# Slots computed in the turn of the choice, scatters in five portions, and Gelu evaluated twice on ScalarE

**Profile.** One profiled execution on the slowest core, in us unless ns is written; L12 is line 12 of the kernel. 1 busy time (PEld: TensorE's weight loads), 2 busy tenths in 40 slices (PEclk: granted clock), 3 DMA queues, 4 the chain that ended last, 5 costly groups with the idle time before them and its releaser, 6 DMA issues. The chain is left out here.

```text
span 1886.0 us, 38458 instructions
## 1 busy us (share of the span) xinstructions
PE 1597.9 (85%) x10427; PEld 1304.1 (69%) x10427; DVE 1482.8 (79%) x3399; ACT 1238.0 (66%) x2362; POOL 890.6 (47%) x652
## 2 busy tenths in 40 slices
PE   5754299999999993656499999999999999698988
PEld 3332299999999992545367777777777777487877
DVE  4785388888888883655399999999999999477785
ACT  2576166666666661444399999999999999223231
POOL 2257300000000004565488998989899987123232
PEclk9786599999999996877699999999999999799999
DMA  2545567666766654776798888888888886112110
GB/s 61 206 158 190 197 207 228 218 210 223 231 222 213 217 176 132 234 231 213 215 281 270 262 269 258 269 260 266 268 259 270 259 260 191 48 34 58 42 45 23
DMA packets 290433, 371.37 MB, mean 197 GB/s; under 512 B 66773, under 2 KB 176278, under 8 KB 289878
## 3 DMA queue, kind: packets, MB, share of 16 engines
q1 hardware_dynamic: 283990, 353.95, 60.3%
q0 software_dynamic: 6400, 16.92, 2.7%
HBM read 301.76 MB, written 69.03 MB: 197 GB/s over the span
## 5 line engine op out<-in xcount | busy, mean ns | idle before, releaser
L1882 ACT ACTIVATE att_probs<-att_negated,att_neg_max 128x512 f32<-128x512 f32 x512 | 373.1, 729 | 24.9 <-DVE att_neg_max L1929 24.9
L1938 DVE TENSOR_TENSOR att_pT_lo<-att_pT_bank,att_pT_hi 128x512 fp32r<-128x512 f32 x512 | 351.2, 686 | 0.4 <-ACT att_pT_hi L1890 0.3
L1426 POOL DMA_INDIRECT qkv_e_row<-scratch_e_rows,qkv_slots x64 | 64.4, 1007 | 554.0 <-DMA qkv_slots<-scratch_slots 537.3
L1836 PE MATMUL att_pT_bank<-kept_ident,att_probs 128*128 128x128 f32 x2048 | 307.8, 273 | 0.0
L1890 ACT CAST att_pT_hi<-att_pT_bank 128x512 fp32r<-128x512 f32 x512 | 296.1, 579 | 7.0 <-PE att_pT_bank L1836 1.4
L1836 PEld LDWEIGHTS att_pT_bank<-kept_ident,att_probs 128*128 128x128 f32 x2048 | 256.4, 141 | 43.7 <-issue 0.7
L1827 PE MATMUL att_score_bank<-att_qk 128*128 128x512 f32 x512 | 241.5, 472 | 25.2 <-DMA att_qk<-scratch_qk_rows 22.4
L1235 ACT ACTIVATE moe_hid<-moe_up_bank,moe_b 128x256 f32<-128x256 f32 x312 | 131.1, 471 | 173.8 <-PE moe_up_bank L1193 163.7
L1848 PE MATMUL att_mix_bank<-att_pT_hi,att_v 128*33 128x512 f32 x512 | 222.9, 435 | 1.1 <-ACT att_mixed L1896 1.1
L1848 PE MATMUL att_mix_bank<-att_pT_lo,att_v 128*33 128x512 f32 x512 | 202.5, 396 | 0.0
L1207 PE MATMUL moe_down_bank<-moe_w_hi,moe_hid_hi 128*128 128x256 f32 x624 | 182.3, 292 | 11.2 <-DVE moe_hid_lo L1272 11.1
(11 more groups left out here) (346 smaller groups left out, 4133.2 us busy)
## 6 DMA issues: line engine op xcount, KB each, us to landing
moe_w<-in_L_cond_exp_w_dram SPq DMA_DIRECT2D x78, 1024.0 KB, 7.1
attention_ahead_bias<-in_fside_Bx16xSxS_dram SPq DMA_DIRECT2D x64, 1024.0 KB, 5.9
att_bias<-in_fside_Bx16xSxS_dram SPq DMA_DIRECT2D x64, 1024.0 KB, 6.1
att_qk<-scratch_qk_rows SPq DMA_DIRECT2D x384, 64.0 KB, 5.1
moe_x<-scratch_x_slots SPq DMA_DIRECT2D x39, 256.0 KB, 2.7
scratch_e_rows<-moe_out SPq DMA_DIRECT2D x39, 256.0 KB, 2.1
scratch_v_rows<-qkv_v_parts SPq DMA_DIRECT2D x8, 1056.0 KB, 9.3
att_v<-scratch_v_rows SPq DMA_DIRECT2D x128, 66.0 KB, 4.7
```

Of the source, the lines that this page charges most:

```text
L1426: eng.indirect_dma_start(e_row[h][j][:, t, :], None, k["e_rows"], bass.IndirectOffsetOnAxis(slots[h][:, 2 * t + j:2 * t + j + 1], 0)).then ...
L1836: last = eng.transpose(pT_bank[s % 4][:, c * P:(c + 1) * P], probs[s % 4][:, c * P:(c + 1) * P], k["ident"][:])
L1882: eng.activation(probs[s % 4][:], negated[s % 4][:], ACT.Exp, bias=neg_max[s % 4][:], scale=-1.0).then_inc(probs_ready, 1)
L1938: eng.tensor_tensor(pT_lo[j % 2][:, :, cols], pT_bank[s % 4][:].rearrange("p (c q) -> p c q", q=P), pT_hi[j][:, :, cols].bitcast(F32), ALU ...
```

**Starting point.**

| what | value |
|---|---|
| median of 3 runs | 1887.48 us (1887.13 to 1890.65) |
| the profiled execution | 1887.79 us, span 1886.0 us |
| TensorE matmul busy | 1597.9 us (85%) |
| VectorE busy | 1482.8 us (79%) |
| ScalarE busy | 1238.0 us (66%) |
| GpSimd busy | 890.6 us (47%) |

**Reference program.**

```python
x = layer0(x)      # down 256->64, gelu, one expert matrix per batch, up 64->256, residual, layer norm
# layer 1: norms, style, router, mixture of experts
probs = softmax(h_flat @ router_w)
gates, idx = top_k(probs, 2); gates = gates / gates.sum(-1, keepdims=True)
hid = relu(einsum('nd,edf->nef', h_flat, exp_w1) + exp_b1)     # 8 experts, 256 -> 1024
y = einsum('ned,ne->nd', einsum('nef,efd->ned', hid, exp_w2) + exp_b2, combine)
# layer 2: attention of 16 heads with bias and mask, then
x = x + (ctx @ Wo + bo)
h = _ln(x) * g2 + beta2
u = h @ W1 + b1                                                # 256 -> 1024
x = x + (u * sigmoid(1.702 * u)) @ W2 + b2
x = rotate(x, theta, phi)
```

**Change tried.** In routing, the count on TensorE and the slot computation on VectorE (`count`, `assign`) move from the next turn to the end of the turn that chose the experts. On GpSimd the eight tiles of the pair before are scattered in five portions of 1, 1, 2, 1 and 3 tiles, two transfers to a tile, instead of three of 3, 2 and 3. In the feed-forward stage ScalarE evaluates the Gelu twice from the same bank, once into hid and once into the rounded hid_hi; VectorE no longer copies hid to hid_hi and only subtracts. TensorE's wait for a free up bank is now for both evaluations.

```diff
--- before.py
+++ after.py
@@ -685,8 +685,6 @@
                 def body(i, next, after, before=True):
                     if next:
                         up(i + 1, 1)
-                    if before:
-                        count(i - 1)
                     if after:
                         for h in two:
                             turn_x(i + 2, h, free=(zT_sb, 2 * i + h + 1))
@@ -699,6 +697,7 @@
                         logits(i, h)
                     if after:
                         up(i + 2, 0)
+                    count(i)
                     if next:
                         for h in two:
                             turn_z(i + 1, h, free=(rows_sb, 2 * i + h + 1))
@@ -722,7 +721,6 @@
                     body(i, True, True)
                 body(PAIRS - 2, True, False)
                 body(PAIRS - 1, False, False)
-                count(PAIRS - 1)
 
             @block.scalar
             def _(eng):
@@ -855,16 +853,22 @@
                                                    h_rows[:, 2 * i + t // TT, t % TT, :], None).then_inc(scattered, 16)
 
                 def body(step, i, next, before=True):
+                    part = iter(zip((0, 1, 2, 4, 5), (1, 2, 4, 5, T2)))
+
+                    def some():
+                        if before:
+                            scatter(i - 1, range(*part.__next__()))
+
                     for h in two:
+                        some()
                         if next:
                             root(step, 0, 2 * i + 2 + h, h)
                         time_root(2 * i + h, h)
-                    scattered_by = (0, 3, 5, T2)
-                    for n in range(3):
-                        if before:
-                            scatter(i - 1, range(scattered_by[n], scattered_by[n + 1]))
-                        if next and n < 2:
-                            root(step, 1, 2 * i + 2 + n, n)
+                    for h in two:
+                        some()
+                        if next:
+                            root(step, 1, 2 * i + 2 + h, h)
+                    some()
 
                 step = Chain(eng, pool)
                 for level in two:
@@ -968,14 +972,13 @@
                         if next:
                             add_residual(step, i + 1, h)
                         time_moments(step, i, h)
-                    if before:
-                        assign(step, i - 1)
                     for h in two:
                         style(step, i, h)
                     if next:
                         for h in two:
                             first_affine(step, i + 1, h)
                     choose(step, i)
+                    assign(step, i)
 
                 eng.memset(zeros[:], 0.0).then_inc(zeroed, 1)
                 for h in two:
@@ -996,7 +999,6 @@
                     assert step.n == per_pair, step.n
                 step = Chain(eng, dve, ahead_of_loop + (PAIRS - 2) * per_pair)
                 body(step, PAIRS - 1, False)
-                assign(step, PAIRS - 1)
 
 
 
@@ -1996,7 +1998,7 @@
         wo_ps, x4_ready, base_ready = m.sem("wo_ps"), m.sem("x4_ready"), m.sem("base_ready")
         moments, var_ready, rstd_ready = m.sem("moments"), m.sem("var_ready"), m.sem("rstd_ready")
         z_ready, zT_ps, hT_sb, hT_split = m.sem("z_ready"), m.sem("zT_ps"), m.sem("hT_sb"), m.sem("hT_split")
-        up_ps, hid_sb, hid_high, hid_split = m.sem("up_ps"), m.sem("hid_sb"), m.sem("hid_high"), m.sem("hid_split")
+        up_ps, hid_high, hid_split = m.sem("up_ps"), m.sem("hid_high"), m.sem("hid_split")
         down_ps, y_ready, rotate_step, rotated_ready = m.sem("down_ps"), m.sem("y_ready"), m.sem("rotate_step"), m.sem("rotated_ready")
         stored = [m.sem(f"stored{h}") for h in two]
         passed_sp, passed_pool, passed_dve = (m.sem(f"passed_{name}") for name in ("sp", "pool", "dve"))
@@ -2105,7 +2107,7 @@
                     for f in range(FC):
                         if next and f == EARLY:
                             turn_heads(*following(i, h))
-                        eng.wait_ge(hid_sb, FC * b + f + 1)
+                        eng.wait_ge(hid_high, FC * b + f + 1)
                         cols = slice(f * P, (f + 1) * P)
                         pairs = [p for c in range(DC) for p in
                                  three(1, True, lambda wt: wt[:, c, cols], lambda n: (hT_hi, hT_lo)[n][:, c, :])]
@@ -2131,7 +2133,7 @@
                         if t == TT - 1 or (not next and t == TT // 2 - 1):
                             last.then_inc(down_ps, 1)
 
-                eng.sem_inc(hid_sb, 2)
+                eng.sem_inc(hid_high, 2)
                 eng.sem_inc(y_ready, 1)
                 turn_heads(0, 0)
                 project(0)
@@ -2161,8 +2163,9 @@
                             heads_high(b + 1)
                         eng.wait_ge(up_ps, FC * b + f + 1)
 
-                        eng.activation(hid[:, f, :], up_bank[f % 2][:], ACT.Gelu_apprx_sigmoid, bias=k["b1"][:, f:f + 1]
-                                       ).then_inc(hid_sb, 1)
+                        for dst in (hid, hid_hi):
+                            last = eng.activation(dst[:, f, :], up_bank[f % 2][:], ACT.Gelu_apprx_sigmoid, bias=k["b1"][:, f:f + 1])
+                        last.then_inc(hid_high, 1)
                     if next:
                         affine(b + 1)
 
@@ -2242,9 +2245,7 @@
                     for f in range(FC):
                         if next and f == EARLY:
                             heads_low(b + 1)
-                        eng.wait_ge(hid_sb, FC * b + f + 3)
-                        eng.tensor_copy(hid_hi[:, f, :], hid[:, f, :]).then_inc(hid_high, 1)
-                        eng.wait_ge(hid_high, FC * b + f + 1)
+                        eng.wait_ge(hid_high, FC * b + f + 3)
                         eng.tensor_tensor(hid_lo[:, f, :], hid[:, f, :], hid_hi[:, f, :].bitcast(F32), ALU.subtract
                                           ).then_inc(hid_split, 1)
                     if next:
```

**Predicted.** It took TensorE to set the feed-forward pace, stopped by VectorE's late heads split, and the last scatter to hold up the mixture of experts: 1887.5 - 26 (feed-forward) - 7 (routing) = 1854 us, range 1844 to 1867 us.

**Effect.** The edit saved 1.6% of the run time.

The changed kernel takes 1856.82 us (median of 4 runs, 1855.87 to 1860.79); the kernel before took 1888.44 us beside it. The ratio is 0.9835, with a 95% interval of 0.9817 to 0.9854: 31.6 us faster. The profiled executions differ by 31.7 us (spans of 1886.0 and 1854.3 us).

What follows compares the result with a forecast made beforehand.

Steps and rivals of the forecast that it cites:

- The direction: Whole kernel: faster by over 0.2%, chance 0.95; within 0.2%, 0.03; slower by over 0.2%, 0.02.
- the main step: Feed-forward stage: TensorE's stops ahead of the output projection, 3.1 us each and about 21 us in all, would go.
- the reason for VectorE's lateness: Feed-forward stage: VectorE makes headsT_lo only after six rounds of rounding and subtracting, so TensorE stops once per batch.
- the last batch: Feed-forward stage, last batch: 1 us would be removed.
- A seventh stop: Feed-forward stage, just ahead of the window read: one more stop, bringing 18.5 us for six to about 21 us.
- The clock: Feed-forward output projection: TensorE's slower clock follows a stop, 5.49 us against 3.12 us; about 6 us would be removed.
- What ScalarE costs: Feed-forward stage: the second Gelu (0.69 us) fits almost exactly into ScalarE's idle time; 2 us given back where it runs late.
- Routing: Routing stage: slots a turn earlier give 5 us and earlier roots 3 us, about 1 us given back; net 7 us.
- 1 us lost to the count: Routing: TensorE counts before it turns the next z and so waits for the choice; about 1 us given back.
- The queue term: Routing: with slots a turn earlier GpSimd issues scatters while it would idle, ahead of the mixture of experts; 5 us.
- The 3 us from roots: Routing: scatters delay GpSimd's roots, ScalarE waited 3.02 us for one; earlier roots would gain 3 us.

**Why the prediction came out nearly right.**

The forecast was 1854 us; 1856.8 us was measured. The direction and the main step held: the stops ahead of the projection are gone. Several terms of the sum were off, and the reason for VectorE's lateness had been missed. That the total came so close is in part luck, as the errors point both ways: the forecast took 2.5 us too much for the stops, 1.5 us too little for ScalarE and 1.5 us too much for routing, but 1.8 us too little for the slow projections and 0.7 us too little for the last batch; and 1.5 us of the two traces' difference lies in the stretch between, which the change does not touch.

**The main cause.** In six of the eight batches TensorE stopped for up to 3.1 us ahead of the output projection, until VectorE had split the attention's output (the heads) into its high and low parts. The change takes the rounding copy of the Gelu's output off VectorE, and the stops go: they were 18.5 us in all. With this part alone, routing as before, the kernel took 1860.7 us against 1886.7 us. With VectorE still making the copy, into a tile that nobody reads, it took 1881.1 us, with stops of 15.2 us. From its first transposes of z to the end of the trace the feed-forward stage took 255.6 us before and takes 230.9 us now; with the copy kept in this way it took 249.4 us.

**Why VectorE was late.** The forecast put it down to six rounds of two operations per chunk, a rounding copy and a subtraction. That step fails. Beside an idle GpSimd the two operations take 1.12 us together and fit into the 1.38 us that TensorE takes per chunk (one of the eight parts of the up projection); what does not fit is the stretch of 7.1 us in which GpSimd rotates the batch before, when the same operations take 1.03, 1.43, 2.11 and 2.77 us, 5.1 us more than the same four would take alone. With the copies kept and most of GpSimd's rotation left out the kernel (its output mostly zero, its stores as large) took 1855.8 us against 1884.8 us and had no such stop. The change halves the operations that VectorE must bring through that stretch and catch up on after it; it doesn't remove the collision (the subtraction still takes 1.05 us on average). The Trainium skill, "SBUF — State Buffer", section "Who interferes with whom", says that a VectorE instruction with two SBUF inputs contends with a GpSimd instruction that reads SBUF, because the second input comes through the read interface that both engines share. It also says that a VectorE copy or cast can contend with GpSimd when it runs in a two-port mode, and that whoever issues first then holds the shared pair of ports for the whole instruction while the other is fully blocked. The trace of the kernel before agrees: each of VectorE's four operations ends 0.1 to 0.6 us after one of GpSimd's. In which mode the copies ran, no profile here shows.

**A seventh stop.** Beside the six stops that it had read, the forecast counted one in the first batch, just ahead of the stretch it had looked at, and so took 21 us for what was 18.5 us. There was none. No earlier batch is being rotated then, so VectorE's copies take 0.43 us and it keeps up; the change made this batch 0.5 us longer.

**The clock.** The forecast gave 6 us for projection matmuls that run slower behind a stop. The six projections took 26.5 us before and take 18.7 us now: 7.8 us. Before, two of them took 5.49 us at a granted clock of 0.50, the lower of the clock's two levels (1.2 GHz), two took 4.66 us at a mean of 0.63, and two took 3.12 us at 1.00, the upper level (2.4 GHz). In stretches of 30 us from 1660 us on the granted clock was 0.94, 0.89, 0.94, 1.00, 1.00 and 0.95 before, and is 1.00 in all six now. The forecast's step that the slower clock follows a stop holds only for some: before, two of six projections behind stops of 3.1 us ran in 3.12 us, and in the kernel with the unread copy, behind stops of up to 2.6 us, five of six.

**What ScalarE costs.** The forecast gave back 2 us in all. By an estimate from the trace it is 3.5 us. The seven rounds from the first to the last Gelu of a batch take 11.02 us now and took 10.52 us, so 0.5 us in each of seven batches. Two Gelus and the heads' copy are just longer than what TensorE leaves. The last batch and the end gained 1.7 us where 1 us was forecast. The stage gained 24.7 us where 26 us was forecast.

**Routing.** The forecast was 7 us: 5 us because GpSimd issues scatters while it would idle, so that the last pair's start earlier, 3 us from earlier roots (the reciprocal square roots that GpSimd computes for the norms), and 1 us lost to the count. The start of the mixture of experts moved by 5.5 us in the two traces (over all runs it lies at 217.9 to 220.6 us with the routing of before, and at 213.4 and 214.6 us with the changed one), and with the routing part alone the kernel took 1880.9 us against 1886.7 us. The queue term held: the last pair's first scatter starts at 180.6 us and no longer at 185.7 us. It still queues: its slots are ready at 177.1 us, and GpSimd is busy with the pair before until 180.6 us. With the slots computed as early but the scatters put back into three portions behind the roots, the last pair started at 187.6 us and the kernel took 1863.5 us.

The 3 us from roots is the step that fails. ScalarE's wait of 3.02 us for a root is gone, and the last choice of experts does come 3.3 us earlier (172.0 us for 175.3 us), but GpSimd's queue, and not the choice, decides when the last pair's scatters start. Over all of routing (47 to 215 us) little is won on roots: ScalarE waited 12.8 us for them before and waits 12.6 us now, and VectorE waited 0.3 us and now waits 4.5 us, 2.69 us of it for a root of the last pair that GpSimd computes behind scatters. TensorE's waits for the choice ahead of the count went from 3.1 to 8.8 us; how much of that reaches the start of the mixture of experts, no run separates.

**What stays open.** What decides whether the clock falls behind a stop was not tried. Nor was the change's order of scatters with the slots computed a turn later.

**What to carry to other kernels.**

- When an engine is late by its sum of operations, look at the single rows before moving work off it: the operation that takes 0.4 us in one place and 2.1 us in another is colliding, and here taking away the other side of the collision was worth as much (29 us, in a kernel that leaves out most of the rotation) as taking away half of the work (24 to 26 us).
- A longest wait that is removed by reordering alone can come back one step later in the same queue. Moving the heads' split ahead won 11 to 14 us, taking the copy away 24 to 26 us.
- Data that is ready earlier is worth only what the queue behind it can start earlier. In an in-order queue, put small portions where it would idle for other engines, and count what they delay.

**What the runs showed of the hardware.**

- With the same data and shape, VectorE's fp32 copy from SBUF to SBUF of 128x512 took 0.43 us beside an idle GpSimd and up to 2.11 us beside GpSimd's operation on 128x1024; the subtraction of two SBUF tiles took 0.69 us and up to 2.77 us. GpSimd's own time changed less: its four rotation operations of a batch took 7.1 us beside copies and subtractions and 7.6 us beside subtractions alone; the last of them took 2.45 us and then 2.72 us.
- Two Gelus in a row on 128x512 start 0.59 us apart, though the profile shows 0.69 us for each.
- The same 24 projection matmuls took 5.49 us at a granted clock of 0.50, 4.66 us at 0.63 and 3.12 us at 1.00.
- On GpSimd, most scatters of 128 rows start 1.27 us apart when it does nothing else (0.96 us each and 0.30 us between). A few take up to 1.89 us, so the last pair's 16 took 22.1 us of its queue.
